# A macaron block on one core: the FFN's second product moved two tiles behind the first, relus on ScalarE, copies on VectorE

**Profiler page.** How to read it: one execution, slowest core, us unless ns; L and a number is a source line. 1 busy time by engine, 2 the same in 40 slices (tenths; PEclk the granted TensorE clock), 3 DMA queues, 4 the chain that set the end, 5 groups by cost and what they waited for, 6 DMA issues and landing times.

```text
span 644.2 us, 13525 instructions
## 1 busy us (share of the span) xinstructions
PE 504.6 (78%) x4058; PEld 454.2 (71%) x4058; DVE 332.2 (52%) x1220; ACT 276.2 (43%) x892; POOL 267.2 (41%) x288
## 2 busy tenths in 40 slices
PE   2995399899799991127787888687899899089995
PEld 2995298899699991015666766567799799089994
DVE  2457555466366651014676575775275655045552
ACT  1320045345344540017777757743354345034542
POOL 1156656445544446300000035054653545555544
PEclk9999999799899996558999888986599999779998
DMA  8913455666666621370000001032465564366640
GB/s 243 356 47 131 142 205 198 200 211 219 192 223 225 213 107 37 86 202 2 1 2 2 2 23 50 1 122 79 143 217 207 174 228 171 109 200 214 225 173 21
DMA packets 72933, 90.21 MB, mean 140 GB/s; under 512 B 11261, under 2 KB 49410, under 8 KB 72736
## 3 DMA queue, kind: packets, MB, share of 16 engines
q1 hardware_dynamic: 63504, 71.23, 33.8%
q0 software_dynamic: 8640, 17.52, 8.4%
q10 hardware_dynamic: 720, 0.60, 0.4%
HBM read 23.81 MB, written 19.62 MB: 67 GB/s over the span
## 4 chain that ended last, share of the span: by engine, by line
PE 56%; ACT 12%; DVE 10%; issue 7%; DMA 6%; SPq 4%; POOL 2%; POOLq 0%; ACTq 0%; DVEq 0%
PE bank L979 22%; PE bank L992 18%; PE bank L945 5%; PE bank L935 3%; PE bank L967 3%; DMA out_x<-y_rows,tile_rows 2%; ACT k_by_head L504 2%; ACT qkv L485 2%; PE bank L1049 2%; ACT q_by_class L501 2%; ACT probs L511 2%; SPq L388 2%; POOL x L428 2%; ACT probsT L493 1%; DVE v_pairs L810 1%
## 5 line engine op out<-in xcount | busy, mean ns | idle before, releaser
L420 POOL DMA_INDIRECT sorted_rows<-x_sb,rows x128 | 123.2, 962 | 230.8 <-DVE rows L665 166.9
L464 ACT ACTIVATE hT<-bank,stage_w 128x128 f32<-128x128 f32 x426 | 125.7, 366 | 168.2 <-PE bank L979 164.9
L979 PE MATMUL bank<-xT,stage_w 128*128 128x128 f32 x1136 | 167.7, 293 | 3.2 <-ACT xT L456 2.2
L979 PEld LDWEIGHTS bank<-xT,stage_w 128*128 128x128 f32 x1136 | 145.5, 200 | 25.0 <-issue 25.0
L992 PE MATMUL bank<-w_sb,hT 128*128 x1136 | 158.4, 285 | 0.1
L992 PEld LDWEIGHTS bank<-w_sb,hT 128*128 128x128 f32 x1136 | 145.7, 201 | 0.7 <-issue 0.5
L428 POOL DMA_INDIRECT x<-y_rows,tile_rows x71 | 70.5, 992 | 73.0 <-DMA x<-y_rows,tile_rows 34.9
L428 POOL DMA_INDIRECT out_x<-y_rows,tile_rows x71 | 70.5, 993 | 68.5 <-DMA out_x<-y_rows,tile_rows 37.5
L746 DVE TENSOR_SCALAR hT<-bank,stage_w 128x128 f32<-128x128 f32 x142 | 49.7, 350 | 76.8 <-PE bank L979 73.9
L763 DVE SCALAR_TENSOR_TENSOR y_rows<-bank,residual 128x128 f32<-128x128 f32 x142 | 41.4, 292 | 59.2 <-PE bank L992 58.3
L737 DVE TENSOR_SCALAR x_stage<-tile_rows 128x128 f32<-128x128 f32 x142 | 51.2, 362 | 31.5 <-DMA tile_rows<-sorted_rows 30.7
(11 more groups left out here) (95 smaller groups left out, 446.1 us busy)
## 6 DMA issues: line engine op xcount, KB each, us to landing
stage_w<-w_pack SPq DMA_DIRECT2D x142, 322.0 KB
tile_rows<-sorted_rows SPq DMA_DIRECT2D x142, 68.0 KB
x_sb<-x SPq DMA_DIRECT2D x16, 268.0 KB, 5.4
x_sb<-in_x SPq DMA_DIRECT2D x16, 256.0 KB, 5.4
w_pack<-in_w SPq DMA_DIRECT2D x1, 2048.0 KB, 9.5
w_sb<-in_w SPq DMA_DIRECT2D x1, 2048.0 KB, 10.7
sorted_rows<-x_sb,rows POOLq DMA_INDIRECT x128
sorted_rows<-filler SPq DMA_DIRECT2D x17, 68.0 KB, 7.9
```

The source lines that it names most:

```text
L420: pool.indirect_dma_start(out=sorted_rows, out_offset=bass.IndirectOffsetOnAxis(ap=rows[k][:, t:t + 1], axis=0), in_=x_sb[:, groups[k][0] ...
L464: last = nc.scalar.activation(hT[:, n % 2, c, :], bank[n % 2][:, c * P:(c + 1) * P], ACT.Relu, bias=bias)
L979: last = nc.tensor.matmul(mine, stage_w[:, w, c * P:(c + 1) * P], xT[:, n % 2, :], start=True, stop=True)
```

**Old kernel.**

| what | value |
|---|---|
| median of three runs | 642.11 us (641.47 to 646.2) |
| profiled execution, its own time | 645.95 us |
| its span | 644.2 us |
| TensorE matmul busy (PE) | 504.6 us, 78% |
| VectorE busy (DVE) | 332.2 us, 52% |
| ScalarE busy (ACT) | 276.2 us, 43% |
| GpSimd busy (POOL) | 267.2 us, 41% |
| L979, first product | 167.7 us, 1136 records |
| L992, second product | 158.4 us, 1136 records |
| L464, relus on ScalarE | 125.7 us, 426 |
| L428, scatters of results, both FFNs | 141.0 us, 142 |

**Computes.**

```python
def ffn(x, gate_w, gate_b, w1, b1, w2, b2):        # 8 experts, D = 128, H = 512
    xf = x.reshape(-1, 128)
    top1 = jnp.argmax(xf @ gate_w.T + gate_b, axis=-1)
    out = jnp.zeros_like(xf)
    for e in range(8):
        h = jax.nn.relu(xf @ w1[e].T + b1[e])
        y = h @ w2[e].T + b2[e]
        out = out + jnp.where((top1 == e)[:, None], y, 0)
    return out.reshape(x.shape)

# x is [32, 256, 128] float32: 8192 tokens of 128 channels
x = x + 0.5 * ffn(layernorm(x), ...)               # FFN 0
x = x + attention(layernorm(x), ...)               # windows of 256, 16 heads of 8 channels
x = x + 0.5 * ffn(layernorm(x), ...)               # FFN 1
```

**Change tried.** The second product of a tile follows the first by two tiles instead of one, and the transposition runs two tiles ahead instead of one. The hidden banks are three instead of two (banks 0 to 2), the transposed rows use two banks, and the staged rows and their transposes have four slots each. ScalarE does all four relus of a tile and VectorE copies the transposed rows. The residual has three slots. SyncE loads the weights of a list's first quad before its rows only in the first list; in the others they come after the rows of the first two quads. The scatters of FFN 1, and the reuse of an output bank in both FFNs, wait on the sum; the scatters of FFN 0 still wait for the moments after it.

```diff
-    HC_ACT = 3
+    AHEAD = 2
+    DEEP = 4
+    HIDDEN = 3
...
             if k[1] == LAST:
-                return bank[7][:, 0:n]
+                return bank[3][:, 0:n]
...
                     sp.wait_ge(tabled, list_no[f, g] + 1)
-                    stage_weights(f, *quads[0])
+                    if g == 1:
+                        stage_weights(f, *quads[0])
                     wait_landed(sp, pool_no["rows", (f, g), groups[f, g][1] * R - 1])
...
                         if q < len(quads):
                             load_rows(f, *quads[q])
-                        if q >= 2:
+                        if q >= 2 or g > 1:
                             stage_weights(f, *quads[q - 1])
...
# ScalarE
                 def relu(i):
                     n = number(f, i)
-                    act.wait_ge(h_a_done, n + 1)
-                    for c in range(HC_ACT):
...
+                    act.wait_ge(h_done, n + 1)
+                    for c in range(HC):
...
-                copy_xT(0)
                 for i in range(WORK):
                     relu(i)
-                    if i + 1 < WORK:
-                        copy_xT(i + 1)
...
# VectorE
-                stage(0)
-                stage(1)
-                for i in range(WORK):
-                    relu(i)
-                    if i + 2 < WORK:
-                        stage(i + 2)
-                    if i >= 1:
-                        take_output(i - 1)
...
+                for i in range(DEEP):
+                    stage(i)
+                for i in range(AHEAD):
+                    copy_xT(i)
+                for i in range(WORK + AHEAD):
+                    if i + AHEAD < WORK:
+                        copy_xT(i + AHEAD)
+                    if i + DEEP < WORK:
+                        stage(i + DEEP)
+                    if i < WORK:
+                        add_residual(i)
+                    if i >= AHEAD:
+                        take_output(i - AHEAD)
...
# TensorE
-                transpose_x(0)
+                for i in range(AHEAD):
+                    transpose_x(i)
                 for i in range(WORK):
                     hidden(i)
-                    if i + 1 < WORK:
-                        transpose_x(i + 1)
-                    if i >= 1:
-                        output(i - 1, of_quad[(i - 1) % QUAD])
+                    if i + AHEAD < WORK:
+                        transpose_x(i + AHEAD)
+                    if i >= AHEAD:
+                        output(i - AHEAD)
...
-                output(WORK - 1, of_quad[(WORK - 1) % QUAD])
+                for i in range(WORK - AHEAD, WORK):
+                    output(i)
```

More of the change, by code:

```diff
@@ L245, in macaron_kernel @@
         stage_w = sb("stage_w", [P, WEIGHT_SLOTS, PACK])
[L246 to L249, removed]
+        x_stage = sb("x_stage", [P, DEEP, D])
+        xT = sb("xT", [P, DEEP, P])
+        hT = sb("hT", [P, HIDDEN, HC, P])
+        residual = sb("residual", [P, 3, D])
         V_SLOTS = 3
@@ L283, in macaron_kernel @@
         x_staged, xT_done, xT_copied = sem("x_staged"), sem("xT_done"), sem("xT_copied")
-        h_a_done, h_v_done, relu_a, relu_v = sem("h_a_done"), sem("h_v_done"), sem("relu_a"), sem("relu_v")
+        h_done, relu_done = sem("h_done"), sem("relu_done")
         y_done, residual_ready, y_ready = sem("y_done"), sem("residual_ready"), sem("y_ready")
@@ L351, in stage_weights @@
                         freed = m - WEIGHT_SLOTS + 1
-                        sp.wait_ge(h_v_done, freed)
-                        sp.wait_ge(relu_a, freed)
-                        sp.wait_ge(relu_v, freed)
+                        sp.wait_ge(h_done, freed)
+                        sp.wait_ge(relu_done, freed)
                         sp.wait_ge(residual_ready, freed)
@@ L425, in _ @@
                     s = ring(f, i)
-                    pool.wait_ge(y_ready, number(f, i) + 1)
+                    pool.wait_ge(y_ready if f == 0 else y_summed, number(f, i) + 1)
                     pool.wait_ge(landed[q % 2], 16 * (q // 2))
@@ L451, in experts @@
             def experts(f, chores):
[L453 to L457, removed]
                 def relu(i):
                     n = number(f, i)
-                    act.wait_ge(h_a_done, n + 1)
-                    for c in range(HC_ACT):
[L463 to L466, removed]
-                copy_xT(0)
+                    act.wait_ge(h_done, n + 1)
+                    for c in range(HC):
+                        last = nc.scalar.activation(hT[:, n % HIDDEN, c, :], bank[n % HIDDEN][:, c * P:(c + 1) * P],
+                                                    ACT.Relu,
+                                                    bias=stage_w[:, n % WEIGHT_SLOTS, HID + c:HID + c + 1])
+                    last.then_inc(relu_done, 1)
                 for i in range(WORK):
                     relu(i)
-                    if i + 1 < WORK:
-                        copy_xT(i + 1)
                     if i in chores:
@@ L518, in _ @@
                         deviation(("ffn0", at))
-            act.wait_ge(pack_loaded, 48)
             experts(0, {})
@@ L734, in stage @@
                     dve.wait_ge(rows_loaded[quad_of(f, i)], 16 * quad_count(f, i))
[L735 to L741, removed]
-                    n = number(f, i)
[L743 to L749, removed]
+                    if n >= DEEP:
+                        dve.wait_ge(xT_done, n + 1 - DEEP)
@@ new lines, in stage, with copy_xT @@
+                    nc.vector.tensor_scalar(x_stage[:, n % DEEP, :], tile_rows[:, s, 0:D],
+                                            tile_rows[:, s, C_MEAN:C_MEAN + 1], tile_rows[:, s, C_RSTD:C_RSTD + 1],
+                                            ALU.subtract, ALU.mult).then_inc(x_staged, 1)
+                def copy_xT(i):
+                    n = number(f, i)
+                    dve.wait_ge(xT_done, n + 1)
+                    nc.vector.tensor_copy(xT[:, n % DEEP, :], bank[6 + n % 2][:, 0:P]).then_inc(xT_copied, 1)
@@ L751, in add_residual @@
                 def add_residual(i):
                     n, s = number(f, i), ring(f, i)
-                    dve.wait_ge(w_staged[n % WEIGHT_SLOTS], 16 * (n // WEIGHT_SLOTS + 1))
+                    w = n % WEIGHT_SLOTS
+                    dve.wait_ge(w_staged[w], 16 * (n // WEIGHT_SLOTS + 1))
+                    if n >= 3:
+                        dve.wait_ge(y_summed, n - 2)
                     nc.vector.scalar_tensor_tensor(
-                        out=residual[:, n % 2, :], in0=stage_w[:, n % WEIGHT_SLOTS, HID + HC:PACK], scalar=0.5,
+                        out=residual[:, n % 3, :], in0=stage_w[:, w, HID + HC:PACK], scalar=0.5,
@@ L761, in take_output @@
                     dve.wait_ge(residual_ready, n + 1)
-                    summed = y_summed if f == 0 else y_ready
                     nc.vector.scalar_tensor_tensor(
-                        out=y_rows[:, s, 0:D], in0=bank[4 + n % 2][:, 0:D], scalar=0.5, in1=residual[:, n % 2, :],
-                        op0=ALU.mult, op1=ALU.add).then_inc(summed, 1)
+                        out=y_rows[:, s, 0:D], in0=bank[4 + n % 2][:, 0:D], scalar=0.5, in1=residual[:, n % 3, :],
+                        op0=ALU.mult, op1=ALU.add).then_inc(y_summed, 1)
                 def take_moments(i):
@@ L771, in take_moments @@
                     nc.vector.bn_stats(y_rows[:, s, D:OUT_W], y_rows[:, s, 0:D]).then_inc(y_ready, 1)
-                stage(0)
-                stage(1)
-                for i in range(WORK):
-                    relu(i)
-                    if i + 2 < WORK:
-                        stage(i + 2)
-                    if i >= 1:
-                        take_output(i - 1)
[L781 to L785, removed]
+                for i in range(DEEP):
[11 more added lines that the diff above has]
+                        take_output(i - AHEAD)
+                    if f == 0 and i >= AHEAD + 1:
+                        take_moments(i - AHEAD - 1)
                     for step in chores.get(i, ()):
                         next(step)
-                take_output(WORK - 1)
                 if f == 0:
@@ L878, in _ @@
             whole(list_tiles((0, 3)))
-            dve.wait_ge(pack_loaded, 48)
             experts(0, {})
@@ L966, in transpose_x @@
                     pe.wait_ge(x_staged, n + 1)
-                    nc.tensor.transpose(bank[6][:, n % 2 * P:(n % 2 + 1) * P], x_stage[:, n % 2, :],
-                                        ident).then_inc(xT_done, 1)
+                    if n >= 2:
+                        pe.wait_ge(xT_copied, n - 1)
+                    nc.tensor.transpose(bank[6 + n % 2][:, 0:P], x_stage[:, n % DEEP, :], ident).then_inc(xT_done, 1)
                 def hidden(i):
@@ L974, in hidden @@
                     pe.wait_ge(xT_copied, n + 1)
+                    if n >= HIDDEN:
+                        pe.wait_ge(relu_done, n + 1 - HIDDEN)
                     for c in range(HC):
[L976 to L979, removed]
```

(30 more changed lines are left out.)

**Effect.** The edit hardly moved the run time (+0.45%).

| | before | after |
|---|---|---|
| median of 42 runs each | 646.24 us | 648.81 us |
| lowest to highest | 638.47 to 651.27 us | 641.73 to 654.89 us |
| ratio, 95% interval | | 1.0045 [1.0024, 1.0066] |
| profiled execution, its own time | 645.95 us | 655.6 us |
| its span | 644.2 us | 653.8 us |

The change made the kernel about 0.45% slower, 2.6 us between the medians, where 635 us and a gain were forecast. The profiled execution of after lies 1% above its own median, so its trace is read for paces, gaps and their releasers, not for its total. Its span is 9.6 us longer than that of before: from the first transposition to the last scatter of results, FFN 0 takes 4.3 us more and FFN 1 2.1 us more, and the stretch between the two, attention, 3.4 us more.

What follows compares the result with a forecast made beforehand. Scatters of results were taken to bound FFN 0 and nearly FFN 1, with little of TensorE's saving on the path: 642 - 3 (FFN 0) - 3 (FFN 1's tail) - 1 (earlier ranking) = 635 us, range 627 to 642 us, 8 times in 10.

Steps and rivals of the forecast that it cites:

- The loop that held a tile: Steady state: first product, three relus, copy, first product hold a tile at 2.14 us; opened, 1.97 us, 24 us over 142 tiles.
- scatters bound FFN 0: End of FFN 0: 12 scatters still issued after 244 us, products done; TensorE idles 27.37 us until x is read back.
- TensorE would end FFN 0 about 15 us earlier: FFN 0: the opened loop and shorter stalls end TensorE's work about 15 us earlier, little of it on the path.
- some of the stalls: Tiles 16 and 40: rows loaded before weights shorten some stalls there, 4.38 us at tile 40 of FFN 0.
- 7.5 scatters would save 0.5 us each: FFN 0: weight traffic ending 15 us sooner gives 7.5 scatters 1.5 us instead of 2.0 us, saving 3.8 us.
- denser traffic take back 1 us: FFN 0: denser traffic takes back about 1 us of the scatters' 3.8 us saving, leaving 3 us.
- FFN 1's tail would give about 3 us: FFN 1: the tail's 31 tiles save 5.3 us in TensorE, of which scatters let about 3 us pass.
- earlier ranking 1 us: Some 1 us gained from the last rows being ranked earlier.
- The way to a slower time that was named: Denser weight copies lengthen about 140 scatters by 0.1 us; VectorE leaves two or three half tiles undone at FFN 1's stall: 649 us.

**Why the prediction was wrong.**

The main cause: GpSimd's queue of scatters, each of which waits for the landing of the one two before it, holds the end of FFN 0 and the restart at tile 40 of both FFNs, and in the tail of FFN 1, at 1.93 us a scatter, it was no faster than TensorE at its new 1.90 us a tile. With scatters four deep and nothing else changed the kernel before took 611.44 us and the changed one 571.19 us (the kernel before as it is took 643.12 us alongside); with two deep they took 646.24 and 648.81 us. The change is worth 40 us where the queue is off the path and nothing where it is on it.

**The loop that held a tile: right, and undersized.** The prediction read that the first product, ScalarE's relus, the copy of the next rows and the next first product closed a loop of 2.14 us, and that opening it gives 1.97 us. The tile takes 1.90 us: 142 x 0.24 = 34 us of TensorE time instead of 24 us. Besides the loader's gap of 0.17 us, the first product got 0.07 us shorter: its eight records span 1.13 us before and 1.06 us after.

**That scatters bound FFN 0: right.** The prediction read 12 scatters issued after 244 us, when the products of FFN 0 are done, and 27.37 us of idle TensorE. After the change that wait is 38.10 us.

**That TensorE would end FFN 0 about 15 us earlier, and the traffic of weights with it: the first step that failed.** In the trace before, TensorE's last work of FFN 0 ends 27.37 us ahead of 271.26 us, at 243.9 us; after, at 275.45 - 38.10 = 237.4 us, 6.5 us earlier. Its waits for staged rows took the rest: in FFN 0 they grew from 13.2 to 24.9 us, 8.9 us of it at tile 40. The prediction let "some of the stalls" shorten because SyncE now loads rows first. But the stall's other condition, the landing of the last scatter of rows, is in the same queue: that scatter is issued at 160.32 us before and at 163.83 us after. TensorE came to tile 40 sooner, at 158.1 us instead of 168.6 us, and waited 13.29 us instead of 4.38 us. A queue that bounds the end of a stage also bounded its middle.

**That 7.5 scatters would save 0.5 us each and denser traffic take back 1 us: the second step that failed.** From FFN 0's first result to its last there are 86 scatters. Their issues span 161.0 us before (104.61 to 265.61 us), 1.89 us from one to the next, and 163.8 us after (105.92 to 269.75 us), 1.93 us. The last copies of weights are issued only 4 to 6 us earlier; 26 scatters follow them instead of 22, but 1.72 us apart instead of 1.57 us. From the last scatter of rows on the queue of FFN 0 took 105.3 us before and 105.9 us after, so the earlier end of the copies brought nothing, and up to that one it took 57.9 us instead of 55.7 us. That denser copies slow the scatters is seen best in the tail of FFN 1, where both traces run without stalls. Windows of the kernel before, then of after (busy times of PE, PEld, DVE, ACT, POOL with counts, then clock, DMA share, GB/s):

```profile
566.00:600.00 34.00, 33.89 (x255) 31.79 (x255) 16.75 (x61) 15.02 (x57) 17.33 (x19) 0.92 0.66 218
600.00:624.00 24.00, 23.91 (x194) 22.13 (x193) 12.62 (x45) 11.98 (x46) 13.10 (x14) 1.00 0.58 203
```

```profile
571.00:600.00 29.00, 28.99 (x236) 28.59 (x237) 15.64 (x62) 14.88 (x52) 13.25 (x14) 0.92 0.77 258
600.00:624.00 24.00, 24.00 (x217) 24.00 (x217) 13.22 (x51) 14.52 (x52) 10.81 (x11) 1.00 0.67 233
```

The DMA engines go from 0.66 and 0.58 busy to 0.77 and 0.67, and GpSimd issues 14 + 11 scatters in 53 us, 2.1 us each, where it issued 19 + 14 in 58 us, 1.8 us each. With copies of weights of 66 KB instead of 322 KB a tile, W1 left out from the seventh tile on, the changed kernel took 620.0 us and a scatter of FFN 0's queue 1.74 us, so the copies do cost the queue time. The Trainium skill, "DMA: Bandwidth & Descriptors", section "Anatomy of one DMA — SWDGE (gpsimd) path", says that the fixed part of a DMA is mostly its completion latency, about 2 us; by that, as an estimate, a queue of depth two would need about 1 us for a scatter. In the traces the issue alone takes 1.3 us (0.98 us busy and 0.30 us idle), the last 12 scatters of FFN 0, when nothing else moves, come 1.54 us apart, and those under traffic 1.9 us, so the estimate from the page is less than this queue pays. The same page, section "Latency and other measured facts", says that lighter load on HBM makes the fixed cost smaller; the copies of weights run between places in SBUF, and making them smaller still made the scatters quicker, so here the traffic of the DMA engines themselves counts.

**That FFN 1's tail would give about 3 us and earlier ranking 1 us: failed, with the opposite sign.** The prediction rightly read that TensorE's end is hardly ahead of the scatters'. It took 1.9 us a scatter from 43 scatters in a window of 82 us that runs 5 us past the last issue at 639.11 us; they came 1.8 us apart. The last scatter of rows came 103.1 us after FFN 1's first transposition before and 100.3 us after, 2.8 us sooner, more than was forecast. The tail more than gave it back: from that issue to the last one, 44 scatters on, it took 80.2 us before and 85.1 us after. With the pace of before FFN 1 would have been 2.8 us shorter; it was 2.1 us longer. The last sum and the last scatter, first in the timeline of the kernel before and then in that of the kernel after:

```profile
636.63 0.29 DVE L763 SCALAR_TENSOR_TENSOR y_rows<-bank,residual 128x128 f32<-128x128 f32 x1 [0.71 <-PE bank L992]
...
639.11 0.98 POOL L428 DMA_INDIRECT out_x<-y_rows,tile_rows  x1 [0.30 <-issue]
```

```profile
637.16 0.29 DVE L753 SCALAR_TENSOR_TENSOR y_rows<-bank,residual 128x128 f32<-128x128 f32 x1 [0.60 <-PE bank L980]
...
648.73 0.98 POOL L431 DMA_INDIRECT out_x<-y_rows,tile_rows  x1 [0.62 <-issue]
```

The last scatter is issued 11.6 us behind the last sum, where it was 2.5 us. So before the change TensorE and the queue ended FFN 1 almost together, and after it the queue ended it alone. With TensorE slowed to 2.29 us a tile instead, the changed kernel took 656.29 us, ratio 1.0209 to the kernel before, and there each scatter of the tail waited for its own sum.

**The range and the chances.** The 635 us stood on a base of 642 us from three runs; 42 runs put the kernel before at 646.24 us. That is 4 us of the 14 us between forecast and median. The other 10 us are the 7 us of gain that were forecast and the 3 us of loss. A chance of 0.52 for a gain over 1% came from counting a gain in a queue whose pace TensorE doesn't set. The way to a slower time that was named had two parts and ended at 649 us. Denser copies stretching the scatters is what the traces point to, at 4.9 us in FFN 1's tail and at most 2.8 us in FFN 0's queue, and not at 0.1 us x 140. VectorE's order did leave tiles undone at the long stall of FFN 1, but that cost the queue nothing: when the last rows were scattered 34 sums were done and 27 results scattered, and 31 when TensorE resumed, so GpSimd never ran out. That 648.81 us came so near 649 us is luck.

**What stays open.** The 0.45% themselves are not isolated. In one trace each, the queue of FFN 0 took 1.86 us a scatter at 2.29 us a tile, 1.89 us at 2.14 us and 1.93 us at 1.90 us, and 1.74 us at both 2.14 and 1.90 us a tile with copies of 66 KB, which fits a cost of denser copies but doesn't show it: the stretch between the FFNs, which has the same work in all, differs by as much, from 188 to 194 us over the eight traces. But the kernel before with SyncE's new order alone measured 1.0036 [1.0003, 1.0069], which the order could explain as well. The changed kernel with the old order of SyncE wasn't tried: by the code, VectorE now stages four tiles ahead and would wait for rows that SyncE holds back until VectorE's later residuals have freed weight slots, which would block both. The changed kernel's trace also has a longer attention stage, 193.6 us instead of 190.2 us from the last scatter of FFN 0 to the first transposition of FFN 1, whose code is the same. The clock granted to TensorE in the 40 us from 385 us on was 0.79 there, and 0.89 in those from 380 us on of the kernel before. No run tells whether the change has a part in that.

**What to carry to other kernels.**

When a stage ends with an in-order queue, find everything that hangs on it before pricing a faster engine: here the same queue also held the restart in the stage's middle, so the saved time turned into longer waits at both places. Take the queue's bound away first (two more semaphores gave 5% by themselves, and 11% with the change); a loop opened on the engine before it then pays in full. A faster consumer also pulls its own traffic closer together, and here that traffic slows the queue that it waits for: 2.1 us a scatter at 233 to 258 GB/s where it was 1.8 us at 203 to 218 GB/s, in one trace each.

**What the runs showed of the hardware that was not expected.**

- Deepening the scatters from two to four took 131 us instead of 165 us for 87 of them in the changed kernel, 1.5 us each, although the traffic over that stretch was higher, 224 GB/s instead of 171 GB/s. The pace of a queue two deep was its waiting for landings, not the bytes.
- Cutting the copies of weights from 322 to 66 KB a tile brought a scatter from about 1.9 us to 1.74 us only, while the DMA engines' busy share over FFN 0 fell from 0.53 to 0.33. The 1.54 us a scatter of the quiet stretch after FFN 0's last tile wasn't reached while rows and results still moved.
